# Expert choice: transpositions of the next batch between the token blocks of z

### What is the reference?

```python
h = _layernorm(x, axis=-1) * (1 + cb) + sb
x = x + gb * _L0_ffn_ref(h, ...)
# _L0_ffn_ref:
logits = xf @ router_w + router_b
S = jax.nn.softmax(logits, axis=-1)
G, idx = jax.lax.top_k(S.T, k)
out = jnp.einsum('ekh,hd->ekd', tokens, expert_w) + expert_b   # one expert_w for all experts
y = jnp.zeros((bs, h), dtype=x.dtype).at[idx.reshape(-1)].add(weighted.reshape(-1, h))
```

### What was edited?

The transpositions of batch b+1, group by group, stand ahead of the four z blocks of batch b. ScalarE reads the logits of batch b before it modulates batch b+1. VectorE normalizes batch b+2 after the softmax of batch b instead of ahead of its biases.

```diff
 @block.scalar
         def step(b, par, last):
             if last == 0:
                 full_of(0, 0)
+            rows_of(b)
             if last is None or last < BATCH - 1:
                 full_of(b + 1, 1 - par)
-            rows_of(b)
             act.wait_ge(s["sub_done"], b + 1)
 @block.vector
             if last is None or last < BATCH - 2:
                 front(b + 2, par)
-            if last is None or last < BATCH - 2:
-                norm(b + 2, par)
             at_least(dve, s["z_stored"], (b - 1) * 16)
             for t in range(TT):
                 ...
             nc.vector.tensor_tensor(prob[:, :, bass.ds(b, 1)]...).then_inc(s["prob_done"], 1)
+            if last is None or last < BATCH - 2:
+                norm(b + 2, par)
 @block.tensor
-        def turn(b):
-            pe.wait_ge(s["norm_done"], (b + 1) * TT)
-            for j in range(KT):
-                at_least(pe, s["full_done"], b * KT + j - 1)
-                for t in range(TT):
-                    last = nc.tensor.transpose(turn_ps[j % 2][:, t * P:(t + 1) * P], xn[:, t, j * P:(j + 1) * P], ident[:])
-                last.then_inc(s["turn_full"], 1)
+        def turn(b, j):
+            if j == 0:
+                pe.wait_ge(s["norm_done"], (b + 1) * TT)
+            at_least(pe, s["full_done"], b * KT + j - 1)
+            for t in range(TT):
+                last = nc.tensor.transpose(turn_ps[j % 2][:, t * P:(t + 1) * P], xn[:, t, j * P:(j + 1) * P], ident[:])
+            last.then_inc(s["turn_full"], 1)
         def step(b, par, last):
             if last == 0:
-                turn(0)
-            if last is None or last < BATCH - 1:
-                turn(b + 1)
+                for j in range(KT):
+                    turn(0, j)
             ...
             for t in range(TT):
                 tok = slice(t * P, (t + 1) * P)
+                if last is None or last < BATCH - 1:
+                    turn(b + 1, t)
                 at_least(pe, s["z_biased"], b * TT + t - 1)
```

### What did one profiled run look like?

One profiled execution on the slowest core, in us unless ns is written; L12 is line 12 of the kernel. 1 busy time (PEld: TensorE's weight loads), 2 busy tenths in 40 slices (PEclk: granted clock), 3 DMA queues, 4 the chain that ended last, 5 costly groups with the idle time before them and its releaser, 6 DMA issues. The chain is left out here.

```text
span 3292.1 us, 59218 instructions
## 1 busy us (share of the span) xinstructions
PE 2698.4 (82%) x18656; PEld 2202.7 (67%) x18657; DVE 2090.2 (63%) x3414; ACT 1657.0 (50%) x4255; POOL 1525.5 (46%) x1422
## 2 busy tenths in 40 slices
PE   6388888888858925999999998499999998099776
PEld 1277777777755614777777776388888887088655
DVE  2388898898965465888878885244444444344377
ACT  0488777888743203888888888211111111233210
POOL 0289999999975523555555554111222212200043
PEclk9599999999988957999999999799999998599998
DMA  3212221122223212111111110311222221644476
GB/s 155 61 53 81 81 81 61 61 81 69 71 95 104 74 64 64 46 59 40 59 47 46 59 40 17 120 51 52 74 74 74 74 74 58 235 153 162 153 214 198
DMA packets 139777, 283.18 MB, mean 86 GB/s; under 512 B 19360, under 2 KB 20896, under 8 KB 138336
## 3 DMA queue, kind: packets, MB, share of 16 engines
q1 hardware_dynamic: 129264, 246.16, 22.3%
q0 software_dynamic: 10240, 33.56, 3.2%
HBM read 189.03 MB, written 90.64 MB: 85 GB/s over the span
## 5 line engine op out<-in xcount | busy, mean ns | idle before, releaser
L345 POOL TENSOR_TENSOR state_out<-state,c_row 128x512 f32<-128x512 f32 x512 | 656.3, 1314 | 68.2 <-DVE state L516 45.8
L516 DVE TENSOR_TENSOR_SCAN state<-decay,drive_ps 128x512 f32<-128x512 f32 x512 | 599.6, 1205 | 88.3 <-PE drive_ps L643 63.7
L1391 ACT ACTIVATE a_prob<-a_prob,a_top 128x128 f32<-128x128 f32 x1024 | 398.1, 396 | 34.8 <-DVE a_top L1496 34.8
L430 ACT ACTIVATE decay<-delta,a_neg 128x512 f32<-128x512 f32 x512 | 355.3, 715 | 79.6 <-DVE state L516 79.2
L1327 POOL TENSOR_TENSOR a_prob<-a_prob,a_inv 128x512 f32<-128x512 f32 x256 | 276.5, 1095 | 224.8 <-DVE a_inv L1508 224.8
L654 PE MATMUL y_ps<-ssm_ident,state_out 128*128 128x128 f32 x2048 | 317.4, 282 | 50.5 <-POOL state_out L345 40.3
L654 PEld LDWEIGHTS y_ps<-ssm_ident,state_out 128*128 128x128 f32 x2048 | 236.4, 144 | 109.9 <-POOL state_out L345 90.2
L424 ACT ACTIVATE u_times_b<-delta_xT,bT 128x512 f32<-128x512 f32 x320 | 228.0, 713 | 5.9 <-PE drive_ps L645 5.8
L2440 POOL DMA_INDIRECT m_x<-scratch_sorted_y,m_slots x64 | 72.1, 1126 | 326.8 <-DVE m_slots L2563 316.8
L1967 ACT CAST f_a_hi<-f_turned 128x512 fp32r<-128x512 f32 x64 | 34.4, 589 | 375.3 <-PE f_turned L2180 375.3
L645 PE MATMUL drive_ps<-ssm_ident,u_times_b 128*128 128x128 f32 x1280 | 201.6, 283 | 25.5 <-ACT u_times_b L424 13.3
(11 more groups left out here) (334 smaller groups left out, 6826.7 us busy)
## 6 DMA issues: line engine op xcount, KB each, us to landing
c_row<-scratch_c_rows SPq DMA_DIRECT2D x128, 256.0 KB, 3.1
m_x<-scratch_sorted_h SPq DMA_DIRECT2D x72, 256.0 KB, 2.6
scratch_sorted_y<-m_y SPq DMA_DIRECT2D x72, 256.0 KB, 2.1
wmod_sb<-in_L_wmod SPq DMA_DIRECT2D x2, 6144.0 KB, 25.0
x_in<-in_x_rows SPq DMA_DIRECT2D x8, 1024.0 KB, 5.7
x_res<-in_x_rows SPq DMA_DIRECT2D x8, 1024.0 KB, 6.3
scratch_x<-x_res SPq DMA_DIRECT2D x8, 1024.0 KB, 5.5
b_x<-scratch_x SPq DMA_DIRECT2D x8, 1024.0 KB, 6.9
```

What stands on the lines that cost most here:

```text
L345: nc.gpsimd.tensor_tensor(out_n[:, i % RING], state[:, i % RING], c_row[:, n % 4], ALU.mult).then_inc(s["out_done"], 1)
L430: nc.scalar.activation(decay[:, i % RING], delta[:, par, j], ACT.Exp, scale=a_neg[:, j, n:n + 1]).then_inc(s["decay_done"], 1)
L516: nc.vector.tensor_tensor_scan(state[:, slot], decay[:, slot], drive_ps[bank_of(i)][:], 0.0, ALU.mult, ALU.add).then_inc(s["scan_done"], 1)
L1391: last = nc.scalar.activation(prob[:, n, k], prob[:, n, k], ACT.Exp, scale=-1.0, bias=top[:, n, k:k + 1], accum_out=sums[:, n, k:k + 1])
```

### How long did it take before?

| what | us |
|---|---|
| median of 3 runs (lowest, highest) | 3298.66 (3291.81, 3300.5) |
| profiled execution: its time, its span | 3293.93, 3292.1 |
| TensorE busy over the span | 2698.4 (82%) |
| first transposition; first z matmul; last z matmul starts | 984.0; 1003.7; 1152.8 |
| TensorE idle before transpositions in that stretch, on x normalized by VectorE | 30.5 |
| the same, on ScalarE's reading of the PSUM buffer (16 times) | 18.4 |
| first batch: low parts done by GpSimd | 993.4 |
| second batch normalized | 994.6 |
| GpSimd's multiplication of one z block by the gate | 1.29 |
| copy of the modulation on VectorE: alone, beside GpSimd | 0.15, 0.84 |

### Did it help?

The edit hardly moved the run time (+0.18%).

The changed kernel takes 3301.82 us (median of 12 runs, 3297.88 to 3309.44); the kernel before, beside it, 3298.15 us (12 runs). The ratio is 1.0018, 95% interval 1.001 to 1.0025: 3.7 us slower, a small difference, but outside its uncertainty. The profiled execution took 3297.88 us, with a span of 3296.1 us.

A forecast was written before the change was run, and what follows sets the result against it. The prediction took TensorE and a loop through ScalarE, GpSimd and VectorE to bound the stage. Six longer cycles (+12.6 us), the first batch (2.5 earlier) and the last (-5.2) summed to +4.9 us: 3303.5 us, range 3292 to 3316.

The forecast's parts named there:

- The normalization ends 6.7 us after the last z block, and TensorE idles 3.5 us: Between batches: VectorE normalizes behind the softmax, 4.1 us with the modulation copy; TensorE finishes the logits (3.2 us), then idles 3.5 us.
- Before the change TensorE waits for a buffer in one place of a batch, 2.08 us: Transpositions in a row after the fourth z block: one 2.08 us buffer wait, which the change hides behind z blocks.
- GpSimd stretches the normalization: VectorE beside GpSimd's gate multiplications (1.29 us a block): four normalizations plus the modulation copy estimated at 4.1 us.
- A cycle becomes 21.8 us: Spacing of batches in the changed stage: 6.7 us to normalized, then 15.1 us; 21.8 us instead of 19.7.
- The cycle before is 19.7 us, so six cycles cost 12.6 us and the last batch gives back 5.2: Batches of z: six longer cycles add 12.6 us; the last, without transpositions, takes 14.5 instead of 19.7 us, -5.2.
- The first batch ends 2.5 us earlier: Start of the stage: the first batch's products start about 4 us earlier, and that batch ends 2.5 us earlier.
- If GpSimd does not slow the normalization, a cycle takes 19.8 us and the kernel 3291.5: Strongest opposing case: normalization takes 2.1 us, the cycle 19.8 us, and the kernel ends 7 us sooner, at 3291.5 us.
- The sum of the forecast, +4.9 us: Whole kernel: +12.6 us for six cycles, 2.5 us earlier in the first batch, -5.2 in the last; sum +4.9 us.

### Why the forecast held, and where its terms were off

The main cause of the measured outcome: moving the normalization behind the softmax costs 5.34 us a batch, and splitting the transpositions gains 4.15 us. With one buffer a normalization cannot start before the last transposition group of the batch has been made and read; in the traced batch ScalarE had read it at 1034.0, 1.3 us before the fourth bias began. So with one buffer a place ahead of the softmax was open too, and no run tried it. With second buffers and an early normalization the split kernel took 16.44 us a batch and 3269.1 us in all; as changed it takes 21.78 us a batch and 3301.8 us; the kernel before took 20.59 and 3298.2 us. Six batches lose 7.1 us by the difference, the first batch gains 4.2 us, and the last one loses 0.3 us.

- *The normalization ends 6.7 us after the last z block, and TensorE idles 3.5 us.* The trace shows that mechanism: a wait of 3.7 us for the normalized x in front of the first transposition, and 4.1 us for the copy and four normalizations, as estimated. The 6.7 was partly luck. Its two stated parts, 2.2 us from the last bias to the probabilities and 4.1, give 6.3, and the forecast gives no reason for the other 0.4. In the trace it lies in the probabilities, which take 0.76 us beside GpSimd instead of 0.23.
- *Before the change TensorE waits for a buffer in one place of a batch, 2.08 us.* There were two places, 2.75 us a batch together. This did not enter the sum, which took the measured spacing of the batches. The second wait, in the kernel before:

```profile
1060.90 1.11 PE L1088 MATMUL b_turn<-b_ident,b_xn 128*128 128x128 f32 x4 [0.68 <-ACT b_full L955]
```

- *GpSimd stretches the normalization.* With GpSimd's multiplications put off until the normalization was done, four normalizations took 1.92 us instead of 2.92 and the copy 0.18 instead of 1.27, and the kernel took 3278.0 us. In the changed kernel the shortest normalization of a block took 0.53 us and the longest 1.55. The Trainium skill's page "SBUF — State Buffer", section "SBUF: two separate sides", describes a port pair under an exclusive lock: of a GpSimd instruction and a VectorE instruction in a two-port mode, or with two inputs in SBUF, the one that starts first holds it for the whole instruction and the other is blocked. The trace agrees: beside GpSimd's multiplications of 1.29 us the copy and the first normalization take 1.27 and 1.55 us, and the three normalizations behind GpSimd's last one follow each other at 0.46 us, so that the four end 1.65 us after it (1040.37 to 1042.02). No run here shows in which mode these instructions ran.
- *A cycle becomes 21.8 us.* Measured 21.78 on average. That the average came out so closely is partly luck: the forecast set 15.1 us from the first transposition to the end of z, with a low clock behind every wait. To the start of the fourth bias it was 13.6 us in the batch whose clock stayed full (1042.16 to 1055.73) and 15.9 where it fell furthest (1062.52 to 1078.45); one batch took 20.4 us, three 21.6 and two 22.7. With the wait filled with matmuls every batch took the short way, 20.4 us.
- *The cycle before is 19.7 us, so six cycles cost 12.6 us and the last batch gives back 5.2.* This step failed in both its parts. 19.7 is the mean of seven spacings, one of which, the last batch, has no transpositions in the kernel before either and takes 14.3 us; the other six took 20.59. The true terms are +7.1 and +0.3 us; the sum is right, +7.4, because the same total of seven spacings was only shared out wrongly.
- *The first batch ends 2.5 us earlier.* It was 4.2 us; this is the term of the sum that was mis-sized. The forecast had the products of the first batch start about 4 us earlier. The logits started 6.15 us earlier and z 5.66; the transposition groups between the blocks of z then took 1.5 us back.
- *If GpSimd does not slow the normalization, a cycle takes 19.8 us and the kernel 3291.5.* This side case was mis-sized by 13.5 us: with the multiplications put off, a batch took 17.8 us and the kernel 3278.0. The forecast kept the low clock in its 15.1 us, but with a wait of 1.07 us instead of 3.72 the clock stayed full.

The sum of the forecast, +4.9 us, stands against 3.2 us in the stage's trace and 3.7 us in the medians; the 1.7 us between it and the trace are the first batch's.

Seen as a price list, the 5.34 us of the late normalization fall into 1.4 us of low clock (21.78 to 20.40 with the wait filled), 2.6 us more with GpSimd out of the way (20.40 to 17.80), and 1.4 us that are left as VectorE's softmax and normalization still end after the logits (17.80 to 16.44). The normalization moved late without the split cost 4 us a batch, and the kernel took 3323.2 us in its one run.

### What carries over to other kernels?

A gain from interleaving is only as good as the buffers behind it: when spreading one engine's work out makes its input busy for longer, look at who refills the input and when; here second buffers, which let the normalization stand early, turned 3.7 us more than the kernel before into 28.9 us less. When a producer is moved, ask what else runs at its new time: GpSimd was multiplying without a pause, from 1035.37 to 1040.37, when VectorE came to its normalization. And take the mean of a loop only over steps that do the same work: first and last ones are to be counted by themselves.

### What did the runs show of the hardware?

Equal waits had unequal results. After an idle of 3.72 us TensorE went on at a granted clock of 1.00, which is 2.4 GHz, with matmuls of 512 columns 0.23 us apart; after one of 3.71 us, in the next batch, it went on at 0.50, which is 1.2 GHz (1062.52 to 1067.20), with 0.43 us between them, and that batch took 2.36 us longer. In the kernel before, no wait in the batches for a PSUM buffer was longer than 2.35 us, and the granted clock was still 0.92 or less in five of six; between these waits stood transpositions alone, so that in one of them 5.05 us passed from the last matmul of z to the first of the logits (1056.62 to 1061.67). The Trainium skill's page "TensorE: Matmul & The Clock Gate", "Part 1: The HAM clock gate (the "warmup" mystery)", has the clock at these two levels, set by how busy the engine has been; the trace agrees as to the two levels, and with the wait filled with unused matmuls the clock stayed at 1.00 in all six batches.

What VectorE loses beside GpSimd shows as busy time, not as idle: the copy of 128x32 elements reads 0.15 us alone and 1.27 us beside GpSimd, and the probabilities 0.23 and 0.76 us. VectorE's busy time in a batch fell from 11.1 to 8.5 us when GpSimd's work was put off, with the same instructions.
